# Sharing the conv weight sums between VectorE and GpSimd, and a new order of the attention and gate work

## The edit

VectorE adds the outer taps of conv tiles 0 and 1 itself. The weights of tiles 2 and 3 are loaded and used in thirds (q, k, v), and GpSimd adds their outer taps, a third at a time. At the start the inverse roots of the halo and of the second block are one instruction, and the halo product stands two matmuls earlier. In attention the late dots, inverses and copies stand in another order, the scores of unit 1 come ahead of the rows of the first gate, and the exponentials of step 1 are split around other work. At the end the rows of the second gate and their copy move behind the second block's columns, into another bank.

```diff
-        cw_in = [sem(f"cw_in{d}") for d in range(DT - 1)]
-        last_cw_in = [sem(f"last_cw_in{m}") for m in range(3)]
+        WHOLE = 2
+        cw_in = [sem(f"cw_in{d}") for d in range(WHOLE)]
+        cw_part_in = [sem(f"cw_part_in{k}") for k in range(3 * (DT - WHOLE))]
...
-        GA_BANK, GB_BANK = 6, 7
+        GA_BANK, GB_BANK = 6, 1
...
-            load_conv(2)
-            for m in range(3):
-                sp.dma_start(cw[:, DT - 1, m], conv_w[DT - 1, :, m]).then_inc(last_cw_in[m], 16)
+            for d in range(WHOLE, DT):
+                for m in range(3):
+                    sp.dma_start(cw[:, d, m], conv_w[d, :, m]).then_inc(cw_part_in[third(d, m)], 16)
...
-            rsqrt(halo_norms, halo_norms, 1, slice(TB, TB + 1))
-            rsqrt(var1, rstd1, 2, slice(1, TB))
-            pool.wait_ge(halo_norms, 2)
+            pool.wait_ge(halo_norms, 1)
+            rsqrt(var1, rstd1, 2, slice(1, TB + 1))
+            pool.wait_ge(rstd1, 2)
...
-            edge_terms(0)
-            edges(0)
-            weight_sums(0)
-            edge_terms(1)
-            edges(1)
-            weight_sums(1)
-            edge_terms(2)
-            edges(2)
-            weight_sums(2)
+            for d in range(WHOLE + 1):
+                edge_terms(d)
+                edges(d)
+            weight_sums(2, 0)
+            weight_sums(2, 1)
             edge_terms(3)
             edges(3)
+            weight_sums(2, 2)
+            for m in range(3):
+                weight_sums(3, m)
...
-            exponentials(1)
             queries(6)
+            exponentials(1, range(HB // 2))
             values(3)
             queries(7)
+            exponentials(1, range(HB // 2, HB))
...
+            for e in range(2):
+                norm2_columns(1, e, h2_hi, h2_hid)
             act.wait_ge(gb_ready, 1)
             nc.scalar.copy(gb_rows[:, :], bank[GB_BANK][:, :]).then_inc(gb_done, 1)
-            for e in range(2):
-                norm2_columns(1, e, h2_hi, h2_hid)
...
             def conv_weights(d):
 
                 dve.wait_ge(cw_in[d], 16)
-                dve.wait_ge(u_summed, d + 1)
+                nc.vector.tensor_tensor(u_sum[:, d], cw[:, d, :, 0, :], cw[:, d, :, 2, :], ALU.add).then_inc(u_step, 1)
+                dve.wait_ge(u_step, d + 1)
...
             keys(0)
+            late_dot(GATE1, 0)
             keys(2)
-            late_dot(GATE1, 0)
-            keys(4)
             late_dot(GATE1, 1)
             late_dot(GATE1, 2)
+            keys(4)
+            late_dot(GATE1, 3)
             maxima(0)
             maxima(1)
             keys(5)
-            late_dot(GATE1, 3)
+            gate(GATE1, 0)
             inverses(0)
-            gate(GATE1, 0)
             late_dot(SHIFT2, 0)
-            keys(6)
-            inverses(1)
             late_dot(SHIFT2, 1)
             late_dot(SHIFT2, 2)
+            keys(6)
+            late_dot(SHIFT2, 3)
             keys(7)
-            late_dot(SHIFT2, 3)
             late_dot(SCALE2, 0)
+            inverses(1)
...
+            scores(1)
             pe.wait_ge(v_done, 4)
             pe.wait_ge(gate_done, 1)
             rows_of(gates[:, 0, :], bank[GA_BANK]).then_inc(ga_ready, 1)
-            scores(1)
             transpose_probs(0)
             transpose_probs(1)
+            scores(2)
             pe.wait_ge(ga_done, 1)
-            scores(2)
             outputs(0)
...
-            pe.wait_ge(gate_done, 2)
-            rows_of(gates[:, 1, :], bank[GB_BANK]).then_inc(gb_ready, 1)
...
             feed_forward(0, 0, h2_lo, 1)
-            pe.wait_ge(gb_done, 1)
+            pe.wait_ge(gate_done, 2)
+            rows_of(gates[:, 1, :], bank[GB_BANK]).then_inc(gb_ready, 1)
```

More of the change, by code:

```diff
@@ L192, in blk, with third @@
             return slice(b * P, (b + 1) * P)
+        def third(d, m):
+            return 3 * (d - WHOLE) + m
         def o_cols(b):
@@ L335, in _ @@
             nc.gpsimd.tensor_scalar(halo_rows[0:2, 0:2], halo_signs[:, :], rstd[0:2, TB:TB + 1], None, ALU.mult).then_inc(halo_ready, 1)
-            pool.wait_ge(halo_norms, 3)
+            pool.wait_ge(halo_norms, 2)
             nc.gpsimd.tensor_scalar(halo_rows[0:2, 2:4], halo_signs[:, :], halo(H_BIAS), None, ALU.mult).then_inc(halo_ready, 1)
             def edge_terms(d):
+                pool.wait_ge(scale1_done, d + 1)
+                nc.gpsimd.tensor_scalar(edge_h[:, d, :], halo_t[:, d, :], scale1[:, d:d + 1], None, ALU.mult).then_inc(edge_step, 1)
                 pool.wait_ge(dot_done[SHIFT1], d + 1)
                 nc.gpsimd.tensor_scalar(edge_t[:, d, :], edge_c[:, :], modc[:, SHIFT1, d:d + 1], None, ALU.mult).then_inc(edge_step, 1)
-                pool.wait_ge(scale1_done, d + 1)
-                nc.gpsimd.tensor_scalar(edge_h[:, d, :], halo_t[:, d, :], scale1[:, d:d + 1], None, ALU.mult).then_inc(edge_step, 1)
                 pool.wait_ge(edge_step, 3 * d + 4)
@@ L353, in edges, with weight_sums @@
                 nc.gpsimd.tensor_tensor(e, e, edge_t[:, d, :], ALU.add).then_inc(edge_done, 1)
-            def weight_sums(d):
-                pool.wait_ge(cw_in[d], 16)
-                nc.gpsimd.tensor_tensor(u_sum[:, d], cw[:, d, :, 0, :], cw[:, d, :, 2, :], ALU.add).then_inc(u_summed, 1)
+            def weight_sums(d, m):
+                pool.wait_ge(cw_part_in[third(d, m)], 16)
+                nc.gpsimd.tensor_tensor(u_sum[:, d, m], cw[:, d, m, 0, :], cw[:, d, m, 2, :], ALU.add).then_inc(u_summed, 1)
             def causal_mask():
@@ L442, in _ @@
             ffn_weights(3)
+            rsqrt(var2, rstd2, 2, slice(TB + 2, TB + 3))
             h2_low(0)
-            rsqrt(var2, rstd2, 2, slice(TB + 2, TB + 3))
             h2_low(1)
@@ L500, in values, with exponentials @@
                 nc.scalar.copy(vh[:, i // 2, (i % 2) * D:(i % 2 + 1) * D], bank[V_BANK[i]][:, :]).then_inc(v_done, 1)
-            def exponentials(w):
+            def exponentials(w, heads=range(HB)):
                 act.wait_ge(max_done, w + 1)
@@ L506, in exponentials @@
                     act.wait_ge(pt_ready, w - 3)
-                for k in range(HB):
+                for k in heads:
                     ins = nc.scalar.activation(prob[:, w // 2 % 2, (w % 2) * HB + k, :], heads_of(s_bank(w))[:, k, :], ACT.Exp,
                                                bias=neg_max[:, w, k:k + 1], accum_out=row_sum[:, w, k:k + 1])
-                ins.then_inc(exp_done, 1)
+                if heads[-1] == HB - 1:
+                    ins.then_inc(exp_done, 1)
             def outputs(u, n):
@@ L628, in conv_weights, with conv_weights_third @@
                 dve.wait_ge(cw_in[d], 16)
-                dve.wait_ge(u_summed, d + 1)
+                nc.vector.tensor_tensor(u_sum[:, d], cw[:, d, :, 0, :], cw[:, d, :, 2, :], ALU.add).then_inc(u_step, 1)
+                dve.wait_ge(u_step, d + 1)
                 nc.vector.tensor_tensor(u_minus[:, d], u_sum[:, d], cw[:, d, :, 1, :], ALU.subtract).then_inc(u_done, 1)
                 nc.vector.tensor_tensor(cw[:, d, :, 1, :], u_sum[:, d], cw[:, d, :, 1, :], ALU.add).then_inc(u_done, 1)
[L633 to L638, removed]
+            def conv_weights_third(d, m):
+                dve.wait_ge(cw_part_in[third(d, m)], 16)
+                dve.wait_ge(u_summed, third(d, m) + 1)
                 nc.vector.tensor_tensor(u_minus[:, d, m], u_sum[:, d, m], cw[:, d, m, 1, :], ALU.subtract).then_inc(u_done, 1)
@@ L675, in _ @@
             modulations1(3)
-            conv_weights(2)
-            for m in range(3):
-                last_conv_weights(m)
+            for d in range(WHOLE, DT):
+                for m in range(3):
+                    conv_weights_third(d, m)
             def gate(part, n):
@@ L806, in _ @@
             maxima(3)
-            inverses(2)
             prob_columns(0)
             prob_columns(1)
+            inverses(2)
+            maxima(4)
             inverses(3)
-            maxima(4)
             maxima(5)
+            prob_columns(2)
+            inverses(4)
             late_dot(SCALE2, 2)
[L814 to L818, removed]
             prob_columns(3)
@@ L822, in _ @@
             maxima(7)
-            late_dot(GATE2, 0)
-            late_dot(GATE2, 1)
+            late_dot(SCALE2, 3)
+            dve.wait_ge(dot_done[SCALE2], DT)
+            nc.vector.tensor_scalar(scale2[:, :], modc[:, SCALE2, :], 1.0, None, ALU.add).then_inc(scale2_done, 1)
             prob_columns(4)
@@ L827, in _ @@
             prob_columns(5)
+            late_dot(GATE2, 0)
             inverses(7)
             last_normalise()
-            late_dot(GATE2, 2)
+            late_dot(GATE2, 1)
             prob_columns(6)
@@ L834, in _ @@
             norm2_variance(0)
-            late_dot(GATE2, 3)
+            late_dot(GATE2, 2)
             norm2(0)
@@ L838, in _ @@
             norm2_variance(1)
+            late_dot(GATE2, 3)
+            norm2(1)
             gate(GATE2, 1)
-            norm2(1)
             h2_low(0)
@@ L884, in _ @@
```

(30 more changed lines are left out.)

## The computation

```python
mod = (silu(c) @ wmod).reshape(c.shape[0], 6, 1, -1)
sa, ca, ga, sb, cb, gb = (mod[:, 0], ..., mod[:, 5])        # 512 values each
ga = (2 * (ga >= 0) - 1) * max(abs(ga), 0.25)               # gb likewise
h = layernorm(x) * (1 + ca) + sa
q, k, v = split(conv1d(h, conv_w, taps=3, 512 -> 3*128) + conv_b)
# blocks of 128 tokens, 16 heads of 64, causal softmax
o = attention(q @ wq + bq, k @ wk + bk, v @ wv + bv) @ wo + bo
x = x + ga * (o @ proj_w + proj_b)
h = layernorm(x) * (1 + cb) + sb
x = x + gb * (h @ (ffn_weight * scales).T)                   # 512 -> 512
```

## The kernel as it stood

| what | us |
|---|---|
| timed, median of 2 runs | 79.2 (77.43 to 80.98) |
| the profiled execution, its own time | 76.41 |
| span of its slowest core (cores: 73.6 to 74.3) | 74.3 |
| busy: PE, DVE, ACT, POOL | 60.2, 54.3, 37.0, 33.6 |
| last conv matmul ends, query and key products start | 27.7 |

### Its profile

The page is one execution under the profiler, slowest core; times in us unless marked ns, Lnnn a source line. Parts: engine busy times, 40 slices in busy tenths (PEclk is TensorE's granted clock), DMA queues, the critical chain, the costliest instruction groups (busy, mean ns, idle before and its releaser), DMA issues.

```text
span 74.3 us, 1355 instructions; the slowest of 8 cores (73.6 to 74.3 us)
## 1 busy us (share of the span) xinstructions
PE 60.2 (81%) x422; PEld 45.4 (61%) x422; DVE 54.3 (73%) x157; ACT 37.0 (50%) x127; POOL 33.6 (45%) x75
## 2 busy tenths in 40 slices
PE   3994998937929999999998794897999978499800
PEld 1332685927729998866464573775886866186700
DVE  1058740852987998579888986998979997957980
ACT  0654041050281047735998349595996412949410
POOL 5847928136079820000325605877756564323000
PEclk9999999999999999999999999999999999999997
DMA  0898999999999999999999810000000000000043
GB/s 0 252 210 258 320 300 278 354 312 301 372 296 362 371 333 346 340 312 319 377 331 251 302 66 0 0 0 0 0 0 0 9 0 0 0 0 0 0 169 114
DMA packets 4042, 13.47 MB, mean 181 GB/s; under 512 B 578, under 2 KB 1218, under 8 KB 3524
## 3 DMA queue, kind: packets, MB, share of 16 engines
q1 hardware_dynamic: 3744, 13.24, 55.8%
q10 hardware_dynamic: 292, 0.16, 0.7%
HBM read 12.87 MB, written 0.52 MB: 180 GB/s over the span
## 4 chain that ended last, share of the span: by engine, by line
PE 43%; DVE 19%; ACT 15%; POOL 9%; DMA 5%; issue 5%; ACTq 0%; POOLq 0%; DVEq 0%
PE bank L895 8%; PE bank L950 7%; ACT mod_area L508 6%; PE bank L1027 5%; DMA vec<-vecs 5%; PE bank L1014 4%; ACT h_hi L531 4%; PE bank L964 3%; DVE mod_area L612 3%; DVE late_w L612 3%; PE bank L983 3%; PE bank L996 3%; PE bank L1038 3%; POOL u_sum L358 3%; DVE neg_max L715 2%
## 5 line engine op out<-in xcount | busy, mean ns | idle before, releaser
L397 POOL TENSOR_TENSOR mod_area<-mod_area,row_inv 128x512 f32<-128x512 f32 x7 | 7.3, 1044 | 16.8 <-DVE row_inv L719 16.8
L508 ACT ACTIVATE mod_area<-bank,neg_max 128x128 f32<-128x128 f32 x32 | 11.4, 379 | 3.9 <-DVE neg_max L715 3.9
L895 PE MATMUL bank<-k_area,cw 128*128 128x128 f32 x72 | 9.7, 278 | 3.4 <-POOL k_area L353 3.4
L895 PEld LDWEIGHTS bank<-k_area,cw 128*128 128x128 f32 x72 | 8.7, 192 | 4.2 <-issue 4.2
L612 DVE SCALAR_TENSOR_TENSOR late_w<-late_w,bank 128x512 f32<-128x512 f32 x16 | 10.4, 678 | 0.0
L950 PE MATMUL bank<-c,w_qkv 128*128 128x256 f32 x32 | 7.7, 384 | 0.0
L508 ACT ACTIVATION_READ_ACCUMULATOR mod_area<-bank,neg_max 128x1 f32 x32 | 7.0, 217 | 0.0
L950 PEld LDWEIGHTS bank<-c,w_qkv 128*128 128x128 f32 x32 | 5.8, 189 | 1.8 <-issue 1.0
L630 DVE TENSOR_TENSOR q_area<-u_sum,cw 128x384 f32<-128x384 f32 x3 | 1.7, 558 | 6.4 <-POOL u_sum L358 6.4
L865 PE MATMUL bank<-zeros 128*128 128x512 bf16 x14 | 5.3, 547 | 1.2 <-DVE zeros L625 1.2
L466 ACT ACTIVATE k_area<-bank,scale 128x256 f32<-128x256 f32 x4 | 1.9, 474 | 7.8 <-DVE scale L623 7.8
(11 more groups left out here) (124 smaller groups left out, 130.4 us busy)
## 6 DMA issues: line engine op xcount, KB each, us to landing
late_w<-mod_late SPq DMA_DIRECT2D x4, 1024.0 KB, 22.0
mod_area<-mod SPq DMA_DIRECT2D x4, 512.0 KB, 10.2
cw<-conv_w SPq DMA_DIRECT2D x3, 576.0 KB, 10.9
w_qkv<-wqkv SPq DMA_DIRECT2D x3, 512.0 KB, 16.3
cw<-conv_w SPq DMA_DIRECT2D x3, 192.0 KB, 13.9
xr<-x SPq DMA_DIRECT2D x2, 256.0 KB, 3.7
wo_w<-wo SPq DMA_DIRECT2D x1, 512.0 KB, 21.0
w<-ffn_w SPq DMA_DIRECT2D x1, 512.0 KB, 25.1
```

Of the source, the lines that this page charges most:

```text
L397: nc.gpsimd.tensor_tensor(p, p, row_inv[:, w, :].unsqueeze(2).to_broadcast((P, HB, P)), ALU.mult).then_inc(norm_done, 1)
L508: ins = nc.scalar.activation(prob[:, w // 2 % 2, (w % 2) * HB + k, :], heads_of(s_bank(w))[:, k, :], ACT.Exp, bias=neg_max[:, w, k:k + 1], ...
L895: return nc.tensor.matmul(conv_part(m, i), weights, ht[:, d, i, :], start=d == 0 and i == DIRECT0, stop=d == DT - 1, skip_group_check=True)
```

## A guess before measuring

The conv was taken as bound by a loop over three engines, not matmul work. Conv 2.9 + attention 0.8 + end 0.4 = 4.1 us off 76.4 to 79.2 us; predicted 74.6 us, range 72.4 to 77.2 us.

## Measured

The kernel now needs 4.1% less time.

The changed kernel takes 73.8 us (median of 11 runs). Set against the kernel before, over the undisturbed executions of both, the ratio is 0.959, with a 95% interval of 0.950 to 0.968: about 4% faster.

A forecast was written before the change was run, and what follows sets the result against it.

The forecast's parts named there:

- One inverse root less and an earlier halo product give about 0.4 us: Start of the kernel, ahead of the conv: one inverse root less gives about 0.4 us, counted within the conv's 2.9 us.
- With the sum on VectorE it can start 2 us earlier, for 0.56 us a tile, and the dots of tiles 1 and 2 come 2 to 3 us earlier: Conv: tile 0's sum starts about 2 us earlier, costing VectorE about 0.56 us per tile; next dots 2 to 3 us earlier.
- Both idle times ahead of conv tiles 1 and 2, 3.2 us, nearly vanish; 0.7 us off for the loads: Conv: TensorE's idle 1.62 and 1.54 us nearly vanish, 3.2 us less, minus 0.7 us for the floor set by weight loads.
- Taking a late dot out of the chain and letting the scores pass ahead of the gate: 0.8 us: Attention: the new order takes at least one late dot off the chain and lets scores pass the gate, 0.8 us.
- The rows and the copy of the second gate leave the chain: 0.4 us: End: four transposes and the gate rows' copy, 0.45 + 0.25 us, leave the chain; part returns as waits, 0.4 us.
- Later stages pass on most of the conv's gain: Behind the conv: later stages, bound by ScalarE and VectorE by turns, pass on most of the 4.1 us sum.
- The rival, that the loads give the whole gain back before the first scores,: Conv to first scores: late weights and modulation parts stall VectorE, leaving about 78.5 us; no chance of its own given.

## Review

### Why the predicted time came out right, and where its steps missed

The main cause of the measured gain is the end of a loop between VectorE and GpSimd. Before the change VectorE stood idle for up to 3.24 us a tile until GpSimd had added the outer taps of the conv weights, and only then made the dots (the scale and shift) of the next tile, for which GpSimd's edges and TensorE were waiting. With the sums of tiles 0 and 1 alone put back on GpSimd, the conv ended 1.41 us later, of the 1.74 us by which the change had moved it forward, and the kernel took 74.93 to 75.74 us, against 73.67 to 73.96 us for a kernel on the same chip that differs from the changed one only in where the second gate's copy stands. The second cause is the new order of the attention work: with the old order behind the new conv the kernel took 74.87 to 75.26 us, and its last projection came 1.1 us later.

The forecast was 74.6 us (72.4 to 77.2) and 4.1 us less; measured were 73.8 us, and 2.7 us less of span (74.3 to 71.6 us, where about 70.5 us had been forecast). That the time came out close is in part luck. 74.6 us and a gain of 4.1 us mean a start of 78.7 us, near the 79.2 us that was the median of two times, 77.43 and 80.98 us; but the kernel before took 76.3 to 77.05 us on the chip of most of the experiments. A start taken too high and a gain taken too large cancelled in part: the same gain off the 76.4 us of the profiled execution would have given 72.3 us, 1.5 us too low. Step by step:

- **One inverse root less and an earlier halo product give about 0.4 us.** It fits, but is not shown by a run of its own: the first conv matmul came at 11.64 us instead of 12.07 us in the mean of the cores. In five further kernels with the new start it came at 11.43 to 12.19 us, and with the old start and an extra load behind it at 11.94 us.
- **With the sum on VectorE it can start 2 us earlier, for 0.56 us a tile, and the dots of tiles 1 and 2 come 2 to 3 us earlier.** Right: the sum of tile 0 started at 10.24 us instead of 12.23 us and took 0.56 us, and the dots started at 12.30 and 16.62 us instead of 14.35 and 19.07 us (slowest core of either kernel).
- **Both idle times ahead of conv tiles 1 and 2, 3.2 us, nearly vanish; 0.7 us off for the loads.** Mechanism right, size wrong; this is the step that failed. TensorE's idle time in the conv fell from 3.16 to 2.09 us in the mean, 1.1 us and not 2.5 us. Two things took the rest. The larger one, 0.92 us in the mean, had no term in the forecast. The change also gives GpSimd the sums of tile 3, which VectorE made before, and cuts its work into thirds; it took the last third of tile 2's sum only after tile 3's edge work, and TensorE waited. Putting that third first brought no more than 0.26 us, since its load and the next third were waiting right behind. The other is the loads. 1.17 us of idle time stayed on tiles 1 and 2, where 0.7 us had been allowed for, and on every core VectorE waited 1.3 to 2.1 us in all for loads. 512 KB more to load moved the end of the conv by nothing in the kernel before (27.16 against 27.17 us) and by 1.3 us in the changed one, on the three cores that kept their clock. Before, the loads had slack behind the loop of engines; once the loop was gone, they set the pace at tiles 1 and 2, and on the slowest core one load that landed at 16.60 us kept 1.41 us of idle time ahead of tile 2. The whole of start and conv gave 1.7 us where 2.9 us had been forecast.
- **Taking a late dot out of the chain and letting the scores pass ahead of the gate: 0.8 us.** A little low. With everything in the conv changed but the old order behind it, the conv ended at the same 25.4 us and the last projection came 1.1 us later. The chain no longer goes through the two late dots, but how much they and the scores brought was not separated. The largest idle time that went is a step which the forecast didn't have: the copy of the transposed probabilities used to stand behind an inverse that was not ready, and TensorE waited 1.15 us for it; now it stands ahead.
- **The rows and the copy of the second gate leave the chain: 0.4 us.** Wrong: about 0.05 us. The four transposes did leave it, but the copy was moved on the same engine, ScalarE, from ahead of the last block's four column tiles to behind them, and both places are ahead of its last copies of y; it had 0.25 us of the chain and now has 0.58 us. With copy and rows put back, this stretch of the chain took 6.49 us, and 6.42 us with the move.
- **Later stages pass on most of the conv's gain.** Right: 1.74 us at the end of the conv and 1.1 us from the order make about the 2.80 us seen at the last projection, and the span fell by 2.7 us.
- **The rival, that the loads give the whole gain back before the first scores,** had its place right and its size wrong: the loads left about a microsecond of idle time in the conv, the conv still ended 1.7 us earlier, and VectorE's wait for the late modulation weights came to 0.4 us in all.

What stays open: no run loads and uses tile 2 whole again in the changed kernel, none puts the start back, and none takes the order of the attention apart.

### What to carry to other kernels

When an idle time that is to be removed sits in a loop of engines, ask what else would have ended it a little later: compare when the loads land with when they are used, tile by tile, and look at what the engine that takes over work has ahead of it in its list. Here 2.0 of the 3.2 us went, and a new wait of 0.9 us came in. Whether loads have slack can be measured by adding bytes to the kernel before and after the change. Moving an operation helps when it passes something that waits for another engine, as the copy of the probabilities did (1.15 us of TensorE's idle time); moved on one engine to the other side of work on the same chain, the gate's copy brought about 0.05 us. And take the start of a forecast from executions like those with which the result will be compared.

### What the runs showed of the hardware

- A loop of engines and an arrival of loads looked different across the cores. Before the change the two idle times of TensorE were 1.61 to 1.62 and 1.54 us on each of the eight cores. After it, the idle time ahead of tile 1 was 0.94 us on core 0, 1.48 us on core 1 and too short to be listed on core 5, where 0.31 us stood ahead of tile 2; the slowest core had 0.36 and 1.41 us. In these kernels the equal waits came from instructions and the scattered ones from loads.
- Adding the outer taps of a tile, 128x384 elements, took GpSimd 992 ns and VectorE 559 ns, a ratio of 1.8. The Trainium skill (GPSIMD Engine Reference, section 3.1, Elementwise) gives 1.96 for an addition over 2,048 elements; the rows here are shorter and agree roughly.
- VectorE's own operations lengthened beside some of GpSimd's: the same 128x128 operation took between 277 and 722 ns. From the tile's view of the kernel after (duration in ns, least, median, most), and from the timeline of the same core:

```profile
L643 DVE TENSOR_TENSOR q_area<-u_sum,cw x6: 277/366/540, 19.6 to 23.7; 128x128 f32<-128x128 f32 x6
L644 DVE TENSOR_TENSOR cw<-u_sum,cw x6: 277/326/722, 19.9 to 23.9; 128x128 f32<-128x128 f32 x6
```
```profile
21.19 1.79 POOL L362 TENSOR_TENSOR u_sum<-cw 128x128 f32<-128x128 f32 x4
22.12 0.54 DVE L644 TENSOR_TENSOR cw<-u_sum,cw 128x128 f32<-128x128 f32 x1
...
23.83 0.70 POOL L370 TENSOR_SCALAR_AFFINE_SELECT mask<-mask 128x512 bf16<-128x512 bf16 x1 [0.15 <-POOL ident_b L367]
23.95 0.72 DVE L644 TENSOR_TENSOR cw<-u_sum,cw 128x128 f32<-128x128 f32 x1
```

The operations beside GpSimd's sums took 0.45 to 0.54 us, and the longest, 0.72 us, ran beside its selection on the mask.

The Trainium skill (SBUF — State Buffer, section on the two separate sides) says that VectorE with two inputs in SBUF and a GpSimd operation that reads SBUF take one pair of ports by turns, each for a whole instruction. The longer operations fit that, but no run separated it from other causes. Sharing one piece of work between these two engines may therefore give less than the sum of both.
- The changed kernel with the extra load had cores at a lowered granted clock in all four executions (means of 0.83 to 0.89 on the eight cores in the profiled one), and the kernel before with the same load in five of ten. Why stays open.
